# Moving a state-space layer's Silus and small projections within and behind a mixture-of-experts stage

**Profile.** How to read it: one execution, slowest core, us unless ns; L and a number is a source line. 1 busy time by engine, 2 the same in 40 slices (tenths; PEclk the granted TensorE clock), 3 DMA queues, 4 the chain that set the end, 5 groups by cost and what they waited for, 6 DMA issues and landing times.

```text
span 961.6 us, 16169 instructions
## 1 busy us (share of the span) xinstructions
PE 818.1 (85%) x4506; PEld 446.4 (46%) x4506; DVE 728.6 (76%) x1714; ACT 517.0 (54%) x2194; POOL 372.4 (39%) x263
## 2 busy tenths in 40 slices
PE   6666999899776799999987699989987779799975
PEld 2222555566333354656532255555642335455642
DVE  0899674788999675678999967478899977666871
ACT  3542565488543185368843256448865318327861
POOL 1376213434275341353256621234417634144410
PEclk9799999999999799999999799999999889899995
DMA  5221000001021100000112100000102100000000
GB/s 213 77 76 36 12 1 2 1 2 50 12 77 46 35 1 2 2 1 1 51 44 76 35 15 1 2 1 1 41 11 78 54 12 1 1 1 1 2 1 11
DMA packets 12175, 26.15 MB, mean 27 GB/s; under 512 B 1520, under 2 KB 1904, under 8 KB 11952
## 3 DMA queue, kind: packets, MB, share of 16 engines
q1 hardware_dynamic: 12080, 25.04, 8.1%
HBM read 23.86 MB, written 1.18 MB: 26 GB/s over the span
## 4 chain that ended last, share of the span: by engine, by line
PE 49%; DVE 29%; issue 14%; ACT 5%; POOL 2%; DVEq 1%; POOLq 0%; ACTq 0%
PE ps L508 11%; DVE h L1009 11%; PE ps L519 6%; DVE d_bx L1001 5%; PE ps L532 4%; PE ps L603 3%; PE ps L356 2%; PE ps L640 2%; ACT prob L802 2%; DVE prob_T L1088 2%; PE ps L430 2%; PE ps L427 2%; PE ps L548 1%; DVE res L1209 1%; PE ps L491 1%
## 5 line engine op out<-in xcount | busy, mean ns | idle before, releaser
L802 ACT ACTIVATE prob<-ps,n_max 128x120 f32<-128x120 f32 (+1 forms) x768 | 268.2, 388 | 24.1 <-DVE n_max L1080 24.1
L1273 POOL TENSOR_TENSOR k_exp<-k_T,const_w 128x960 f32<-128x960 f32 (+1 forms) x92 | 169.8, 1865 | 232.7 <-ACT k_T L755 156.8
L1262 POOL TENSOR_TENSOR hc<-h,c_s 128x512 f32<-128x512 f32 x124 | 156.9, 1268 | 165.0 <-DVE h L1009 165.0
L508 PE MATMUL ps<-k_exp,q_T 128*128 128x480 f32 (+1 forms) x384 | 194.3, 590 | 4.0 <-DVE k_exp L1074 3.7
L1080 DVE TENSOR_REDUCE n_max<-ps 128x4 f32<-128x480 f32 (+1 forms) x192 | 127.7, 665 | 72.7 <-PE ps L508 70.7
L802 ACT ACTIVATION_READ_ACCUMULATOR prob<-ps,n_max 128x1 f32 x768 | 178.6, 233 | 0.0
L741 ACT ACTIVATE ps<-dt,neg_a 128x508 f32<-128x508 f32 x128 | 87.8, 687 | 133.2 <-DVE h L1009 132.5
L1009 DVE TENSOR_TENSOR_SCAN h<-ps,d_bx 128x512 f32<-128x512 f32 x128 | 154.2, 1211 | 0.0
L439 PE MATMUL ps<-hc,const_w 128*128 128x512 f32 x248 | 130.6, 649 | 15.6 <-POOL hc L1262 15.5
L519 PEld LDWEIGHTS ps<-const_w,prob 128*120 128x120 f32 (+1 forms) x768 | 88.0, 138 | 113.5 <-ACT prob L802 69.5
L1088 DVE COPY prob_T<-ps 120x512 f32<-120x512 f32 (+1 forms) x192 | 130.7, 681 | 9.4 <-PE ps L532 4.8
(11 more groups left out here) (142 smaller groups left out, 1082.7 us busy)
## 6 DMA issues: line engine op xcount, KB each, us to landing
c_s<-c_rows SPq DMA_DIRECT2D x64, 256.0 KB, 3.2
rest_w<-rest_w_dram SPq DMA_DIRECT2D x1, 2888.0 KB, 11.6
x_pad<-x_pad_dram SPq DMA_DIRECT2D x4, 262.0 KB, 3.1
x<-x_tok_dram SPq DMA_DIRECT2D x4, 256.0 KB, 2.9
out_dram<-x SPq DMA_DIRECT2D x4, 256.0 KB, 2.1
mamba_w<-mamba_w_dram SPq DMA_DIRECT2D x1, 818.0 KB, 4.6
u<-conv_rep_dram SPq DMA_DIRECT2D x1, 512.0 KB, 5.6
ctx_T<-ctx_T_dram SPq DMA_DIRECT2D x4, 120.0 KB, 2.7
```

What stands on the lines that cost most here:

```text
L508: nc.tensor.matmul(S[k % NS][:, 0:HQ * keys], q_T[:, s * LEN:(s + 1) * LEN], k_exp[s % 2][:, q * HQ:(q + 1) * HQ, 0:keys], start=True, sto ...
L802: ex = nc.scalar.activation(prob[k % NP][:, h_, 0:keys], S[k % NS][:, h_ * keys:(h_ + 1) * keys], ACT.Exp, bias=n_max[k % NP][:, h_:h_ + 1 ...
L1262: nc.gpsimd.tensor_tensor(hc[i % (2 * NM)][:, :], h[n % NM][:, j, :], c_s[n % NCS][:, :], ALU.mult).then_inc(m_hc, 1)
L1273: nc.gpsimd.tensor_tensor(*masked_k(s, half, 2, ATTN[a]["keys"]), ALU.mult).then_inc(at[a, "km"], 1)
```

**Starting point.**

| what | before |
|---|---|
| time, median of 3 runs | 961.3 us (960.41 to 962.27) |
| the profiled execution: its own time, its span | 963.56 us, 961.6 us |
| TensorE (PE) busy | 818.1 us, 85% |
| VectorE (DVE) busy | 728.6 us, 76% |
| ScalarE (ACT) busy | 517.0 us, 54% |
| GpSimd (POOL) busy | 372.4 us, 39% |
| router of the first expert stage starts | 145.70 us |
| next stage's first transpose after it starts | 177.68 us |
| TensorE's granted clock in the first three expert stages, in the fourth | 1.00, 0.89 |

**Reference program.**

```python
# Mamba, up to the scan (d_inner 256, DT_RANK 64, D_STATE 16)
xc, z = split(x @ W_in.T)
xconv = silu(causal_conv4(xc) + conv_b)
x_dbl = xconv @ W_x.T
dt_low, B, C = x_dbl[..., :64], x_dbl[..., 64:80], x_dbl[..., 80:]
dt = softplus(dt_low @ W_dt.T + b_dt)
h = exp(dt * A) * h + dt * B * xconv          # scan over the tokens
out = ((h @ C + xconv * Dp) * silu(z)) @ W_out.T
# mixture of experts: 2 shared halves and 8 experts, 2 of 8 chosen by the gate
sh = square(relu(x @ ws1.T)) @ ws2.T
moe = sum_e gate[e] * (square(relu(x @ w1[e].T)) @ w2[e].T)
x = layernorm(x + sh + moe)
```

**Modification.** Hidden tiles rotate through two banks, 4 and 1, instead of three. Four hidden tiles are made before the shared experts' output; the next group's Silus come behind the fourth rectifier, and z, in banks 5 and 0, behind the shared output. The low-rank, B and C and first time-step projections follow the last expert, in place of five matmuls that only keep the clock; the second time-step projection takes the place of one such matmul in the next stage. The copies of their results stand between and behind the two seeds of the layer norm, and the splits (rectifier and absolute value) of the time steps in the next attention stage, whose second and third scores wait for them. In the last group, which has no successor, only the two banks and the order of the hidden tiles change.

```diff
--- before.py
+++ after.py
@@ -65,7 +65,7 @@
     "s1": dict(layer=3, keys=LEN, own=True, scale=float(1.0 / np.sqrt(DM)), bias=True),
     "x1": dict(layer=4, keys=CTX, own=False, scale=float(DK ** -0.5), bias=False),
 }
-NE = 3
+NE, NHID = 3, 2
 NS, NP, NT = 3, 4, 2
 ND, NM, NCS = 3, 3, 4
 UNITS = STATE * HALVES
@@ -186,8 +186,8 @@
         ps = ctx.enter_context(nc.psum_tensor("ps", [128, 8, TOK], F32))
         MOUT = [ps[:, i, 0:PAIR * DM] for i in (7, 6)]
         TURNED = [ps[:, i, 0:PAIR * DM] for i in (3, 2)]
-        MXC, MZ = [ps[:, i, :] for i in (5, 0)], [ps[:, i, :] for i in (6, 7)]
-        MLOW, MBC, MDT = ps[:, 1, :], ps[:, 3, :], [ps[:, i, :] for i in (1, 3)]
+        MXC, MZ = [ps[:, i, :] for i in (5, 0)], [ps[:, i, :] for i in (5, 0)]
+        MLOW, MBC, MDT = ps[:, 5, :], ps[:, 0, :], [ps[:, i, :] for i in (5, 0)]
         MY = ps[:, 2:4, :]
         DECAYS = [ps[:, i, :] for i in (4, 5, 0)]
         MBB = ps[:, 6, :]
@@ -197,7 +197,7 @@
         P_X, P_Q, P_K, P_V = (P[:, i * 128:(i + 1) * 128] for i in range(4))
         PT, MS = ps[:, 6, :], ps[:, 7, :]
         PTS = [PT, MS]
-        HID, EOUT, LOGITS = S, [PT, MS, ps[:, 2, :]], ps[:, 3, :]
+        HID, EOUT, LOGITS = [ps[:, 4, :], P], [PT, MS, ps[:, 2, :]], ps[:, 3, :]
         FHID, FOUT = ps[:, 1, :], ps[:, 1, :]
         O = [ps[:, 2, :], ps[:, 3, :]]
         O_PV, O_R, O_PROJ = ([o[:, i * 128:(i + 1) * 128] for o in O] for i in (0, 1, 3))
@@ -252,7 +252,6 @@
         CONV_TAPS = {-2: range(0, 2), -1: range(2, 4), 1: range(4, 5), 3: range(5, 8)}
         SPREAD, DECAY, INPUT, SCAN = (1, 3), 0, (1, 4), 4
 
-        DT, ABS = (3, 4), (6, 7)
 
         SOFTPLUS_EXP, SOFTPLUS_LOG = (4, 8), (12, 16)
         PART_BC, DELTA, DELTA_X = (2, 6, 10, 14), (18, 22), (26, 30)
@@ -360,13 +359,14 @@
 
             def project_z(g):
                 for j in range(HALVES):
+                    pe.wait_ge(m_silu, g * 4 + j + 1)
                     nc.tensor.matmul(MZ[j], W("w_z")[:, j * 128:(j + 1) * 128], x_pad[:, :, TAPS - 1:TAPS - 1 + LEN],
                                      start=True, stop=True).then_inc(m_proj, 1)
 
             def project_dt_low(g):
 
                 w_dtlow = W("w_dtlow").rearrange("p (j r) -> p j r", j=HALVES)
-                pe.wait_ge(m_silu, g * 4 + 2)
+                pe.wait_ge(m_silu, g * 4 + 3)
                 for j in range(HALVES):
                     mm = nc.tensor.matmul(MLOW[0:DT_RANK, :], w_dtlow[:, j, :], xconv[:, j, :],
                                           start=(j == 0), stop=(j == HALVES - 1))
@@ -375,6 +375,7 @@
             def project_bc(g):
 
                 w_bc3 = W("w_bc3").rearrange("p (j r) -> p j r", j=HALVES)
+                pe.wait_ge(m_silu, g * 4 + 4)
                 for j in range(HALVES):
                     mm = nc.tensor.matmul(MBC[0:PARTS * 2 * STATE, :], w_bc3[:, j, :], xconv[:, j, :],
                                           start=(j == 0), stop=(j == HALVES - 1))
@@ -505,6 +506,8 @@
                         pe.wait_ge(at[a, "km"], km_count(chain, g, i, q // 2))
                     if k >= NS:
                         after_step(pe, chain, g, "e", k - NS)
+                    elif k >= 1 and following is not None and chain != ["x0"]:
+                        pe.wait_ge(m_abs, following * 2 + k)
                     nc.tensor.matmul(S[k % NS][:, 0:HQ * keys], q_T[:, s * LEN:(s + 1) * LEN],
                                      k_exp[s % 2][:, q * HQ:(q + 1) * HQ, 0:keys],
                                      start=True, stop=True).then_inc(at[a, "s"], 1)
@@ -562,7 +565,10 @@
                 project(0)
                 for p in range(1, PAIRS):
                     turn_pair(before, g, p)
-                keep_clock(IDLE, 1)
+                if following is not None and chain != ["x0"]:
+                    project_dt(following, 1)
+                else:
+                    keep_clock(IDLE, 1)
                 for k in range(NS - 1):
                     scores(k)
                 for k in range(steps + TURN_X - QUADS + 1):
@@ -598,37 +604,26 @@
                 n = SHARED + EXPERTS
 
                 def hidden(i):
-                    if i >= NE:
-                        pe.wait_ge(f_r, g * n + i - NE + 1)
-                    nc.tensor.matmul(HID[i % NE], w1[i], xT[:, :], start=True, stop=True).then_inc(f_h, 1)
+                    if i >= NHID:
+                        pe.wait_ge(f_r, g * n + i - NHID + 1)
+                    nc.tensor.matmul(HID[i % NHID], w1[i], xT[:, :], start=True, stop=True).then_inc(f_h, 1)
 
                 pe.wait_ge(xT_ready[1], g * SG + SG)
                 for s in range(SG):
                     mm = nc.tensor.matmul(LOGITS[:, s * EXPERTS:(s + 1) * EXPERTS], xT[:, s * 128:(s + 1) * 128], W("w_router"),
                                           start=True, stop=True)
                 mm.then_inc(f_rt, 1)
-                if following is not None:
-                    project_z(following)
-                hidden(0)
-                if following is not None:
-                    pe.wait_ge(m_silu, following * 4 + 2)
-                hidden(1)
-                hidden(2)
-                if following is not None:
-                    project_dt_low(following)
-                    pe.wait_ge(f_sub, g + 1)
-                    project_bc(following)
-
+                for i in range(NHID + SHARED):
+                    hidden(i)
                 pe.wait_ge(f_sq, g * n + SHARED)
-                if following is not None:
-                    pe.wait_ge(m_silu, following * 4 + 4)
                 bank = tiles(EOUT[(SHARED - 1) % NE])
                 for s in range(SG):
                     for i in range(SHARED):
                         mm = nc.tensor.matmul(bank[:, s, :], act_sq[i][:, s * 128:(s + 1) * 128], w2[i],
                                               start=(i == 0), stop=(i == SHARED - 1))
                 mm.then_inc(f_o, 1)
-                hidden(NE)
+                if following is not None:
+                    project_z(following)
                 for i in range(SHARED, n):
                     if i + 2 < n:
                         hidden(i + 2)
@@ -640,9 +635,12 @@
                         mm = nc.tensor.matmul(bank[:, s, :], act_sq[i % NE][:, s * 128:(s + 1) * 128], w2[i],
                                               start=True, stop=True)
                     mm.then_inc(f_o, 1)
-                    if following is not None and i in DT:
-                        project_dt(following, DT.index(i))
-                keep_clock(IDLE, 5)
+                if following is not None:
+                    project_dt_low(following)
+                    project_bc(following)
+                    project_dt(following, 0)
+                else:
+                    keep_clock(IDLE, 5)
 
             def feed_forward(g):
                 pe.wait_ge(xT_ready[4], g * SG + SG)
@@ -679,9 +677,9 @@
 
         @block.scalar
         def _(act):
-            def rstd_seed(l, g, parts=1):
-
-                for p in range(parts):
+            def rstd_seed(l, g, parts=1, only=None):
+
+                for p in range(parts) if only is None else (only,):
                     seqs = slice(p * SG // parts, (p + 1) * SG // parts)
                     act.wait_ge(ln_var[l], g * parts + p + 1)
                     nc.scalar.activation(ln_log[:, seqs], var_eps[:, seqs], ACT.Ln).then_inc(ln_logd[l], 1)
@@ -709,10 +707,11 @@
                 nc.scalar.activation(dt[:, j, :], MDT[j], ACT.Relu, bias=W("b_dt")[:, j:j + 1]).then_inc(m_pos, 1)
                 nc.scalar.activation(sp[:, j, :], MDT[j], ACT.Abs, bias=W("b_dt")[:, j:j + 1]).then_inc(m_abs, 1)
 
-            def copy_xdbl(g):
-
+            def copy_dt_low(g):
                 act.wait_ge(m_xdbl, g * 2 + 1)
                 nc.scalar.copy(dt_low[:, :], MLOW[0:DT_RANK, :]).then_inc(m_dtlow, 1)
+
+            def copy_bc(g):
                 act.wait_ge(m_xdbl, g * 2 + 2)
                 nc.scalar.copy(bc_raw[:, :], MBC[0:PARTS * 2 * STATE, :]).then_inc(m_bcraw, 1)
 
@@ -835,7 +834,12 @@
 
                 before = ATTN[chain[0]]["layer"] - 1
                 copy_xT(before, g, 0)
+                early_dt = following is not None and chain != ["x0"]
+                if early_dt:
+                    split_dt(following, 0)
                 take_qkv(0)
+                if early_dt:
+                    split_dt(following, 1)
                 for k in range(steps + TURN_X - QUADS + 1):
                     if k < steps:
                         exps(k)
@@ -863,21 +867,22 @@
                     act.wait_ge(f_h, g * n + i + 1)
                     if i >= NE:
                         act.wait_ge(f_sq, g * n + i - NE + 1)
-                    nc.scalar.activation(act_r[i % NE][:, :], HID[i % NE], ACT.Relu).then_inc(f_r, 1)
-
-                if following is not None:
-                    for j in range(HALVES):
-                        silu_x(following, j)
-                    silu_of_z(following)
```

(20 more changed lines are left out.)

**Estimate beforehand.** TensorE was taken to pace the expert stage: 6.25 us of matmuls removed less 1.0 us of waiting gives 5.25 us per group, three times 15.75, so 961.3 becomes 945.6 us. Range 942.5 to 950.5 us.

**After the run.** Change in run time: -0.99%.

| what | before | after |
|---|---|---|
| time, median of 4 runs | 961.2 us (960.41 to 962.27) | 952.0 us (949.41 to 953.75) |
| ratio, 95% interval | | 0.9901 [0.9876, 0.9927] |
| profiled execution: its time, its span | 963.56, 961.6 us | 952.55, 950.5 us |
| first expert stage, router to next transposes | 31.98 us | 27.01 us |

The account below looks back on a forecast made before the run.

Parts of the forecast that it names:

- the 16 that were forecast: Whole kernel: 5.25 us saved in each of three groups, 15.75 us in all, from 961.3 to 945.6 us.
- 6.25 us of matmuls: Expert stage, per group: low-rank 1.86, B and C 1.89, two time-step projections 2.10, shorter hidden matmuls after them 0.40 us.
- TensorE bounds the stage, so removed matmuls count: Expert stage of three groups: TensorE sets the pace from router to eighth expert tile, so 6.25 us removed counts in full.
- The wait for the Silus: Expert stage before z: table load and first Silu, 1.9 us, mostly filled by shared output; 1.0 us TensorE idle per group.
- The splits (rectifier and absolute value of the time steps) and the scores that wait for them in the next stage cost nothing: Next attention stage: first pair, 1.3 us, fits ScalarE's idle 1.63; second takes a clock matmul's slot; no loss counted.
- The moved projections run where idle matmuls ran before, at no loss: Behind the last expert: projections run beside VectorE's last accumulations and normalisation, in idle matmuls' place; no loss subtracted.
- the forecast sum: Whole kernel: 6.25 - 1.0 = 5.25 us per group, three times 15.75 us saved.
- The slower outcome that it named, half clock in the expert loop itself: Expert loop: new waits halve TensorE's clock, its remaining 12.3 us cost that again per group, near 982 us; slower 0.04.

**Why the time fell by 9 us and not by the 16 that were forecast.**

The main cause of the gain is that TensorE paces the expert stage and lost 6.25 us of matmuls there in each of three groups; the main cause of the shortfall is that these matmuls, moved behind the stage, took the place of wider ones that were there to hold TensorE's clock. That the width costs time was measured in both directions; how it leads to the single falls of the clock is shown only in part.

- **TensorE bounds the stage, so removed matmuls count: right.** The stage, from the router to the next transposes, shrank from 31.98 to 27.01 us, and alike in all three groups, 14.9 us in sum. With the low-rank and the B and C projections (1.86 and 1.89 us) put back among the experts it grew by 3.74, to 30.75 us.
- **The wait for the Silus: right, but what came with it was put at nothing.** The forecast took off 1.0 us per group, as TensorE's idle time until the Silus of the next group let it project z; the stage shows 1.27 (6.25 removed, 4.98 gained). The fourth rectifier ends at 151.02, the table load runs 151.03 to 152.31, the first Silu to 153.03, and z starts at 153.07. From the end of the fourth hidden tile at 150.40 to z are 2.67 us, of which the shared experts' product hides the 1.78 that it took in the chain before (the line below). So the wait itself cost 0.89 us. The rest is in z, 1.98 us long instead of 1.82, and in the four hidden tiles, 3.65 us where three had taken 2.58. Three groups make 0.8 us of the miss. The Trainium skill, "ScalarE: Activation LUTs", section "What ACT_TABLE_LOAD costs", gives about 1.283 us for the load, and this trace agrees with 1.28. It adds a drain of about 1.38 us to each switch; here the load starts 0.01 us behind the rectifier and the Silu 0.02 behind the load, so in this place the measurement shows none of it.

```profile
154.90 1.78 PE ps L628 x16
```

- **The splits (rectifier and absolute value of the time steps) and the scores that wait for them in the next stage cost nothing: right.** With the clock at its full level in both, that stage took 79.50 us against 79.37.
- **The moved projections run where idle matmuls ran before, at no loss: this step failed.** It weighed their lengths alone. The matmuls they replaced, clock matmuls whose results nobody reads, were there to keep the clock, and have 128 rows and 128 columns; the projections have 64 or 96 columns out, or 64 rows in. The kernel before, with nothing changed but six such clock matmuls per group replaced by the narrower shapes, went from 962.8 to 967.4 us (ratio 1.0044, 1.002 to 1.0067). The kernel after, with the same projections widened to 128 by 128 and nothing moved, went from 952.0 to 946.4 us, 15.7 us under the kernel before on the same chip. That this equals the forecast sum is in part luck: between the two profiled executions, 8.2 us of span apart, 3.7 stand in the attention stages behind the experts, 1.8 ahead of the first router and 1.9 in the last group, where nothing was widened. So 3.7 to 5.6 us of the missing 6.5 go with the width, an estimate from these attention stages and from the medians, and 0.8 with the Silus.
- **How the width costs time.** TensorE's granted clock falls to half (1.2 GHz) in the attention stage behind the experts, where TensorE is on the path. After the change that stage took 79.50, 82.28 and 80.32 us in the three groups, at clocks of 1.00, 0.94 and 0.98; with the projections widened 79.50, 79.47 and 79.47, all at 1.00. In the second group the fall begins with the second time-step projection, which replaced a clock matmul, with 4 us at a clock of 0.50. In the third it comes 73 us behind the stage's start; how the projections would bring about a fall so far behind them is not shown. Nor do falls need narrow matmuls: with wide clock matmuls added in five other places, the kernel before had a fall at the start of this stage in its second group, at a clock of 0.80 for 4 us. What the width changed is seen in the executions together: over the whole kernel the granted clock was 0.947 to 0.949 in each of the five with widened projections, and 0.938 to 0.944 in each of the eight with narrow ones (the kernel after, alone and with two matmuls added at its start).
- **Which group pays is not fixed by its work.** With two matmuls added at the start of the kernel after, the second group's stage took 80.42 us instead of 82.28, the first's 80.52 instead of 79.50, and the time was the same, 952.1 us. The Trainium skill, "TensorE: Matmul & The Clock Gate", Part 1, says that a hardware monitor sets the clock by how busy TensorE has been recently, and that its window doesn't restart with the kernel. That the falls moved to other groups under the same work, and that executions of one kernel took 949.41 to 953.75 us, is consistent with the second part. What the monitor counts as busy no run here shows.
- **The range was too narrow, 942.5 to 950.5 us.** It counted uncertainty in the stage alone. The slower outcome that it named, half clock in the expert loop itself, didn't come about: that stage kept a clock of 1.00. The falls came one stage later.

Clock matmuls in five idle places of TensorE, added to both kernels, brought the one before from 963.3 to 957.0 and the one after to 942.6 us, 14.4 apart: with the clock held better in both (0.96 to 0.97 over the whole kernel), the change is worth nearly the 14.9 that its stage shows.

Left open: which of the three projections, and whether few columns or few rows, does the harm. Where only the two time-step projections stood in clock matmuls' places (the others put back among the experts, four clock matmuls in their stead), the attention stages still took 80.4 to 82.3 us in the slowest of ten executions, which points to these two; it wasn't tried alone. The widened kernel also widened the projections ahead of the first group, whose router then started at 143.86 us instead of 145.69; these 1.8 of its 5.6 us may come from that or from ordinary spread (145.74 to 146.04 in four other runs, but 144.50 in one whose start was unchanged). Against the kernel after with two matmuls added at its start, the gain of the widening is less sure: the ratios to the kernel before are 0.9869 [0.9848, 0.9891] and 0.9844 [0.9821, 0.9868].

**What to carry to other kernels.**

A matmul that only keeps the clock does work, and what replaces it must be judged by its shape and not only by its length: where a moved narrow projection can have the full 128 rows and columns at the same length, measure it that way too. Read the gain of a change from its own stage, and then read the stages behind it beside their granted clock, since a stage that is equal at 1.00 and longer at 0.94 lost to the clock and not to the moved work. Where the clock falls at other places in each execution, a range must hold the spread of the executions as well as that of the sum.

**What the runs showed of the hardware that was not expected.**

- Replacing matmuls of 128 by 128 by matmuls of 64 or 96 columns out, or 64 rows in, at like length made the kernel before 4.6 us slower; the reverse in the kernel after made it 5.6 us faster (952.0 to 946.4, a part of it perhaps spread at the kernel's start), and the attention stage's clock in the second and third group went from 0.94 and 0.98 to 1.00.
- TensorE's clock falls in the Mamba stage, where TensorE waits for VectorE, cost 2 to 3 us of each such stage in both kernels: it took 71.0 to 72.1 us at clocks of 0.88 to 0.93, and 69.07 with eight clock matmuls in three of its idle places, at a clock of 1.00. The kernel before, second group:

```profile
487.54:558.62 71.08, 52.13 (x140) 22.70 (x141) 66.64 (x107) 24.60 (x42) 43.15 (x33) 0.90 0.18 53
```
